# A three-layer decoder kernel: the row maxima split before their transpose, and casts, loads, clears and one projection moved to other slots

## The chip, the cores and the metric

The kernel runs on 1 core of one Trainium2 chip (trn2). The metric is the device time in microseconds (us), the median of repeated runs. The core's engines are named as the profile names them: PE (TensorE), DVE (VectorE), ACT (ScalarE), POOL (GpSimd) and SP (SyncE, which here only issues transfers).

## The reference, cut to what matters

```
def reference(x, ctx_512, ...):                      # x (8, 512, 256), ctx (8, 512, 128), 16 heads of 16
    x = x + attn(layernorm(x))                        # self-attention with rotary embedding   (A)
    x = x + xattn(layernorm(x), ctx_512)              # causal attention (B) + cross attention (C)
    x = x + moe(layernorm(x))                         # top-1 of 16 experts, capacity 256
    return x

# each attention, per batch and head:
    q, k = q * cos + rotate_half(q) * sin, ...        # A alone
    att = softmax(q @ k.T * scale)                    # 512 x 512; B masked above the diagonal
    y = att @ v
```

## The kernel before

The sequence of work is 24 attention passes: batch 0 to 7 of A, then B and C of each batch in turn. One pass is one *turn* of 32 *slots* (class `Body`, `SLOTS`), and the turns are numbered from 0 to 23; turns -2 and -1 only prepare. In a turn of kind A, B or C each of the five engines has its own instruction stream, and every stream walks through the same slots, in order, with semaphores between them. Turns 10 to 21 are a loop of six rounds over one B and one C turn; all others are written out. After the turns come the 16 experts, which the change doesn't touch.

A slot t does for two heads and one block of 128 rows or columns:

- *scores for the maxima*, 12 slots ahead (`LEAD`): PE computes q k' into PSUM tensor `psS` (3 banks, line 626, B adds the mask in lines 634 and 638), and DVE takes the negative row maximum of each bank with a TENSOR_REDUCE into `negmax` (line 1004). PE's next scores wait until DVE has freed the bank.
- *scores for the exponents*: PE computes k q' into `psK` (line 656), ACT takes the exponential into `probs` (line 852). The negative maximum is already in this product: two rows of `stack` beside q hold it as a high and a low half in f16.
- *values*: PE multiplies `probs` of three slots before with V into `psO` (line 603).

The maxima of four heads make a *group*; there are four groups in a turn. When its 16 columns are in `negmax` (128 partitions x 16), PE transposes them as float32 into `psM` (16 x 128, line 721), ACT writes the high half to `mrows` (line 883), DVE writes the low half to `mrows` (line 1072), and SP copies both to `stack` with two small transfers (line 496). PE's exponent scores need them from slot 8, 16 and 24 and from slot 0 of the next turn. The transposes stand in slots 5, 13, 21 and 29.

`psM` is one bank, and all side jobs of PE go through it in the order of `jobs()`: the transposes above, the transposes of x (`xT`), the projections of q and k for the pass after the next (`proj`, jobs 0 to 3, line 396), V, the output projection (`out`). A job waits until its predecessor's result has been read out of `psM` (`freed()`). With `nx2 == "B"` (turns 6, 8 and the even ones to 20) a projection is read twice: ACT writes the high half (line 876), and DVE one slot later, behind the two maxima of that slot, writes the low half (line 1065).

With `nx2 == "A"` (turns -2 to 5) a projection goes through the rotary embedding: ACT writes `rope_x` (line 871), SP swaps its partitions with a transfer (line 540), POOL multiplies by cos (line 1247) and sin (1251) and adds (1254), ACT casts the sum to f16 (line 889), POOL subtracts for the low half (1258), and SP stores both halves to `parts_scratch` in DRAM (line 544). The projections stand in slots 10, 14, 18 and 22; the cast and POOL's subtraction come 7 slots later, the store 8. POOL's multiplications by the reciprocal of the softmax sums (lines 1230 and 1234; from slot 6, with nx2 B from slot 9) wait for `recipB`, which SP loads at slot 5 (line 516).

SP brings the q and k of the next pass from `parts_scratch` into the free half of `stack` by eight loads (line 527, 1.5 MB together). In the kernel before they stand in slots 6, 7, 8, 9, 11, 12, 15 and 16 (`load_slots`), each behind a wait for PE's progress. Nine transfers of zeros to DRAM (`clear`, line 458; eight of 1 MB and one of 32 KB) are issued by SP in slots 19 and 27 of turns 1 to 5. All transfers of SP go through one queue, q1.

## Time and profile before

| | us |
|---|---|
| median of 3 runs (lowest, highest) | 1832.97 (1826.26, 1840.64) |
| the profiled execution's own time | 1832.97 |
| its span, first to last instruction | 1831.2 |
| its parts: up to turn 0, turns 0 to 7, turns 8 to 23, experts | 114, 512, 956, 250 |

The span is one profiled execution, and its own time is the median itself. A turn of kind A takes 64 to 69 us here, one of kind B 52 to 56 us, one of kind C 52 to 72 us.

### The profile page before, as it was taken

How to read it: one execution, taken by the hardware profiler on the slowest of the kernel's cores; microseconds unless marked ns; L12 is line 12 of the kernel's file. 1: busy time of each engine (PE TensorE's matmuls, PEld its weight loads, DVE VectorE, ACT ScalarE, POOL GpSimd, SP SyncE). 2: the span in 40 equal slices, each digit the busy share in tenths (PEclk: the TensorE clock that was granted, in tenths of full speed). 3: DMA queues.
4: the chain of work that ended last, by engine and by line, in shares of the span. 5: the costliest groups of instructions: out<-in, count | busy, mean ns of one | idle time of the engine just before them, and what ended most of it. 6: DMA issues, size and time to landing. Idle time of an engine off the chain costs nothing.

```text
span 1831.2 us, 37114 instructions
## 1 busy us (share of the span) xinstructions
PE 1441.5 (79%) x14304; PEld 647.5 (35%) x14304; DVE 1277.9 (70%) x2610; ACT 1040.1 (57%) x2086; POOL 495.4 (27%) x350
## 2 busy tenths in 40 slices
PE   3368877887888888887887888878878868529998
PEld 1122222222223342423433323324234232128897
DVE  2376776777778777786776866857868748426775
ACT  1137666766767667565665655655646646605553
POOL 3344434434510010202203022012021120233554
PEclk9769899989989999998998978979989988759999
DMA  3712333443332233331332233323422331318772
GB/s 89 186 53 76 98 95 113 108 96 103 90 80 62 62 79 79 83 92 45 84 90 75 59 93 79 71 69 81 98 54 68 91 68 38 126 39 275 269 267 72
DMA packets 115636, 176.17 MB, mean 96 GB/s; under 512 B 25121, under 2 KB 85127, under 8 KB 109832
## 3 DMA queue, kind: packets, MB, share of 16 engines
q1 hardware_dynamic: 107536, 158.89, 32.7%
q0 software_dynamic: 5888, 14.24, 2.3%
q8 instruction: 106, 1.74, 0.4%
q10 hardware_dynamic: 2048, 0.83, 0.2%
q14 instruction: 58, 0.48, 0.1%
HBM read 102.72 MB, written 51.18 MB: 84 GB/s over the span
## 4 chain that ended last, share of the span: by engine, by line
PE 47%; DVE 24%; DMA 7%; issue 6%; POOL 5%; SPq 5%; ACT 3%; another core or an unknown queue 2%; ACTq 0%; POOLq 0%; DVEq 0%
DVE negmax L1004 15%; PE psO L603 11%; PE psM L396 9%; PE psS L626 7%; PE psK L396 5%; PE psK L656 4%; PE psS L396 4%; DMA shared<-shared 3%; DMA stack<-mrows 3%; ACT probs L852 2%; PE psM L685 2%; DVE parts L1065 2%; POOL shared L1251 1%; DVE stats L952 1%
## 5 line engine op out<-in xcount | busy, mean ns | idle before, releaser
L1004 DVE TENSOR_REDUCE negmax<-psS 128x1 f32<-128x512 f32 (+3 forms) x1536 | 869.8, 614 | 312.9 <-PE psS L626 156.3
L852 ACT ACTIVATE probs<-psK 128x512 f32<-128x512 f32 (+3 forms) x1536 | 752.7, 543 | 471.1 <-PE psK L656 263.5
L603 PE MATMUL psO<-probs,V 128*32 128x256 f32 (+1 forms) x5632 | 473.4, 411 | 24.8 <-ACT U L844 17.8
L626 PE MATMUL psS<-stack 48*128 48x512 f16 (+3 forms) x1536 | 296.6, 383 | 157.9 <-DVE negmax L1004 136.6
L656 PE MATMUL psK<-stack 50*128 50x512 f16 (+3 forms) x1536 | 295.2, 381 | 39.7 <-DMA stack<-mrows 31.1
L626 PEld LDWEIGHTS psS<-stack 48*128 48x128 f16 x1536 | 75.1, 94 | 501.8 <-DVE negmax L1004 378.6
L603 PEld LDWEIGHTS psO<-probs,V 128*32 128x32 f32 x5632 | 116.2, 112 | 220.6 <-issue 148.2
L1230 POOL TENSOR_TENSOR shared<-packed,recipB 128x1024 f32<-128x1024 f32 x8 | 18.9, 2357 | 366.8 <-DMA recipB<-recip_scratch 366.8
L1209 POOL TENSOR_TENSOR rstd<-lnt,minus_half 128x4 f32<-128x4 f32 x24 | 24.7, 1028 | 299.6 <-DVE lnt L968 299.5
L656 PEld LDWEIGHTS psK<-stack 50*128 50x128 f16 x1536 | 78.8, 98 | 63.6 <-DMA stack<-mrows 38.5
L396 PE MATMUL psM<-xT,wx 128*128 128x512 f16 x288 | 73.0, 391 | 13.5 <-DVE parts L1065 5.7
L685 PE MATMUL psM<-consts,xn 128*128 128x128 f32 x192 | 41.7, 355 | 52.4 <-DVE xn L976 40.8
L1301 POOL DMA_INDIRECT out_dram<-stack,put_to x32 | 76.7, 2398 | 18.2 <-issue 9.2
L1230 POOL TENSOR_TENSOR recipB<-packed,recipB 128x1024 f32<-128x1024 f32 x16 | 39.1, 2446 | 146.6 <-DMA recipB<-recip_scratch 146.6
L396 PE MATMUL psM<-xT,shared 128*128 128x512 f16 x192 | 55.8, 434 | 22.5 <-DVE xT L1077 8.2
L876 ACT ACTIVATE parts<-psM,bias_qk 128x512 f16<-128x512 f32 x64 | 44.0, 688 | 41.1 <-PE psM L396 40.1
L1251 POOL TENSOR_TENSOR shared<-shared 128x512 f32<-128x512 f32 x32 | 40.6, 1270 | 88.4 <-DMA shared<-shared 88.3
L844 ACT COPY U<-psO 128x512 f32<-128x512 f32 x96 | 56.7, 591 | 10.1 <-remote 6.1
L634 PE MATMUL psS<-halves 64*128 64x128 bf16 x512 | 61.1, 235 | 0.0
L668 PE MATMUL psK<-halves 64*128 64x128 bf16 x512 | 57.5, 221 | 0.0
L1085 DVE SCALAR_TENSOR_TENSOR V<-psM,bias_v 128x256 f32<-128x256 f32 x96 | 36.2, 418 | 27.9 <-PE psM L396 27.7
L976 DVE TENSOR_SCALAR xn<-X,lnt,rstd 128x256 f32<-128x256 f32 x96 | 40.0, 459 | 21.7 <-POOL rstd L1209 21.7
(153 smaller groups left out, 1857.8 us busy)
## 6 DMA issues: line engine op xcount, KB each, us to landing
spare<-in_L_ffn_w_dram SPq DMA_DIRECT2D x32, 1024.0 KB, 5.8
parts_scratch<-parts SPq DMA_DIRECT2D x192, 128.0 KB
stack<-parts_scratch SPq DMA_DIRECT2D x96, 256.0 KB, 7.0
stack<-parts_scratch SPq DMA_DIRECT2D x96, 128.0 KB, 4.4
packed<-U SPq DMA_DIRECT2D x192, 64.0 KB
recipB<-recip_scratch SPq DMA_DIRECT2D x48, 256.0 KB
shared<-shared SPq DMA_DIRECT2D x64, 128.0 KB, 2.5
probs<-back_scratch POOLq DMA_DIRECT2D x16, 258.0 KB, 3.1
```

Of the source, the lines that this page charges most:

```text
L396: mm = nc.tensor.matmul(out, left(x, k), right(y, k), start=(k, x, y) == steps[0], stop=(k, x, y) == steps[-1])
L603: mm = nc.tensor.matmul(psO[32 * i:32 * i + 32, q0:q1], v_of(par)[:, kt, 2 * g + i % 2 + PAIRS * (i // 2), :], probs[:, (unit + i % 2) % P ...
L626: mm = nc.tensor.matmul(psS[:, banks[hh], 0:n], stack_of(par, 0)[rows, hp, qt * P:(qt + 1) * P], stack_of(par, 1)[rows, hp, 0:n], start=Tr ...
L634: nc.tensor.matmul(psS[:, banks[hh], n - P:n], unit_a[rows, :], mask_q[rows, :], start=False, stop=False, skip_group_check=True)
L656: mm = nc.tensor.matmul(psK[:, banks[hh], q0:T], stack_of(b.parity, 1)[rows, hp, kt * P:(kt + 1) * P], stack_of(b.parity, 0)[rows, hp, q0: ...
L668: mm = nc.tensor.matmul(psK[:, banks[hh], q0:q0 + P], unit_b[rows, :], mask_k[rows, :], start=False, stop=True, skip_group_check=True)
L685: mm = nc.tensor.transpose(psM[:, tt * P:(tt + 1) * P], xn[:, tt, j * P:(j + 1) * P], ident)
L852: nc.scalar.activation(probs[:, t % P_RING, i, q0:T], psK[:, S_BANKS[t][i], q0:T], ACT.Exp, scale=SM_SCALE / (1 if b.kind == "A" else WSCA ...
L1004: nc.vector.tensor_reduce(negmax[:, g % 2, at:at + 1], psS[:, S_BANKS[u // 2][j], 0:n], AX_X, ALU.max, negate=True).then_inc(s["max_done"], 1)
L1230: nc.gpsimd.tensor_tensor(attn_b if b.prev == "B" else recipB[:, :, :], packed[:, :, :], recipB[:, :, :], ALU.mult).then_inc(s["attn_mul"], 1)
L1251: nc.gpsimd.tensor_tensor(rope_s[:, j % 2, :], rope_s[:, j % 2, :], rope_cs[:, 1, :], ALU.mult).then_inc(s["rope_sin"], 1)
L1301: nc.gpsimd.indirect_dma_start(out=out_rows_dram, out_offset=bass.IndirectOffsetOnAxis(ap=put_to[:, c, st:st + 1], axis=0), in_=eo_sb[c][: ...
```

## The change

- The split of the maxima into halves moves ahead of the transpose. DVE does it in `mparts` (128 partitions, from SBUF to SBUF) with a TENSOR_SCALAR and a SCALAR_TENSOR_TENSOR in slots 4, 12, 20 and 28; PE transposes the f16 halves with four matmuls (8 x 512) in the same slots as before; ACT copies all of it to `mrows` with one instruction; DVE's step on `psM` is gone. The two small transfers take 4 partitions x 512 instead of 16 x 128.
- With nx2 A and a turn number from 0, ACT's cast and POOL's subtraction come 5 slots behind the projection instead of 7, and the store 6 instead of 8.
- With nx2 B the last projection moves from slot 22 to slot 20, which puts it ahead of the transpose of slot 21 instead of behind it.
- The eight loads stand in slots 6 to 9, two in each, without the wait for PE's progress.
- The nine clears are issued by POOL, in slots 10, 18 and 26 of turns 0, 5 and 6, without a wait.

```
-        self.load_slots = (6, 7, 8, 9, 11, 12, 15, 16) if kind else (2, 2, 3, 3, 4, 4, 5, 5)
-        (14, "proj", 0), (16, "proj", 1), (18, "proj", 2), (22, "proj", 3)      # nx2 B
+        (14, "proj", 0), (16, "proj", 1), (18, "proj", 2), (20, "proj", 3)
-        mrows = sb("mrows", [TT * GH, 2, P], F16)
+        mparts = sb("mparts", [P, TT, 2, GH], F16)
+        mrows = sb("mrows", [2 * GH, T], F16)
 sync:
-                    if 1 <= b.n <= 5 and t in (19, 27) and 2 * b.n + t // 27 < 11:
-                        sp.wait_ge(s["av_done"], b.at("av_done", b.av_count(t)))
-                        clear(2 * b.n + t // 27 - 2)
-                                             mrows[:, part, :]).then_inc(s[f"negmax_in_{g % 2}"], 16)
+                                             mrows[GH * part:GH * (part + 1), :]).then_inc(s[f"negmax_in_{g % 2}"], 16)
-                    if b.nxt and t in b.load_slots:
+                    first = 2 if b.n < 0 else 6
+                    if b.nxt and t in range(first, first + 4):
                         sp.wait_ge(s["parts_stored"], b.at("parts_stored"))
-                        if b.kind:
-                            sp.wait_ge(s["av_done"], b.at("av_done", b.av_count(t)))
-                            need(sp, s["lo_out"], b.at("lo_out", j - 1))
+                            if b.n < 0:
+                                need(sp, s["lo_out"], b.at("lo_out", j - 1))
-                        if t == slot + ((6 if b.n < 0 else 8) if b.nx2 == "A" else 2):
+                        if t == slot + (6 if b.nx2 == "A" else 2):
 tensor:
-                            mm = nc.tensor.transpose(psM[0:TT * GH, 0:P], negmax[:, g % 2, :], ident)
+                            pe.wait_ge(s["negmax_split"], b.at("negmax_split", k))
+                            mrow_ps = psM[:, 0:T // 2].bitcast(F16)
+                            for qt in range(TT):
+                                mm = nc.tensor.transpose(mrow_ps[0:2 * GH, qt * P:(qt + 1) * P],
+                                                         mparts[:, qt, :, :].rearrange("p s h -> p (s h)"), ident_h[:, :])
 scalar:
-                                nc.scalar.mul(mrows[:, 0, :], psM[0:TT * GH, 0:P], 1.0 / MSCALE).then_inc(s["negmax_hi"], 1)
-                        if name == "proj" and b.nx2 == "A" and t == slot + (5 if b.n < 0 else 7):
+                                nc.scalar.copy(mrows[:, :], psM[0:2 * GH, 0:T // 2].bitcast(F16)
+                                               ).then_inc(s["negmax_rows"], 1)
+                        if name == "proj" and b.nx2 == "A" and t == slot + 5:
 vector:
+                    if (b.kind and t in (4, 12, 20)) or (b.nxt and t == 28):
+                        view = negmax[:, g % 2, :].rearrange("p (h q) -> p q h", h=GH)
+                        nc.vector.tensor_scalar(mparts[:, :, 0, :], view, 1.0 / MSCALE, None, ALU.mult
+                                                ).then_inc(s["negmax_hi"], 1)
+                        dve.wait_ge(s["negmax_hi"], b.at("negmax_hi", k))
+                        nc.vector.scalar_tensor_tensor(out=mparts[:, :, 1, :], in0=view, scalar=1.0 / MSCALE,
+                                                       in1=mparts[:, :, 0, :], op0=ALU.mult, op1=ALU.subtract
+                                                       ).then_inc(s["negmax_split"], 1)
-                            nc.vector.scalar_tensor_tensor(out=mrows[:, 1, :], in0=psM[0:TT * GH, 0:P], scalar=1.0 / MSCALE,
-                                                           in1=mrows[:, 0, :], op0=ALU.mult, op1=ALU.subtract
-                                                           ).then_inc(s["negmax_rows"], 1)
 gpsimd:
+                    if b.n in (0, 5, 6) and t in (10, 18, 26):
+                        clear(3 * (0, 5, 6).index(b.n) + t // 8 - 1)
-                            if t == slot + (5 if b.n < 0 else 7):
+                            if t == slot + 5:
```

SP from slot 5 to slot 13 of turn 1 (kind A). The swap of partitions is `shared<-shared`, the loads are `stack<-parts_scratch`. Before:

```order
L516 DMA recipB<-recip_scratch 128x1x512 x2
L527 DMA stack<-parts_scratch 16x4096 x2
L527 DMA stack<-parts_scratch 32x4096 x2
L540 DMA shared<-shared 64x512 x2
L527 DMA stack<-parts_scratch 32x4096 x2
L496 DMA stack<-mrows 2x8x128 x2
```

And after:

```order
L505 DMA recipB<-recip_scratch 128x1x512 x2
L514 DMA stack<-parts_scratch 16x4096 x2
L514 DMA stack<-parts_scratch 32x4096 x4
L514 DMA stack<-parts_scratch 16x4096 x2
L528 DMA shared<-shared 64x512 x2
L485 DMA stack<-mrows 2x2x512 x2
```

All eight loads now stand ahead of the swap and of the maxima's transfer; before, four of them (768 KB) stood ahead of the swap and six ahead of the maxima.

DVE in slots 11 to 15 of a B turn, before:

```order
L1004 TENSOR_REDUCE negmax<-psS 128x1 x4
L1077 TENSOR_TENSOR xT<-psM,xT 128x512
L1004 TENSOR_REDUCE negmax<-psS 128x1 x2
L1072 SCALAR_TENSOR_TENSOR mrows<-psM,mrows 16x128
L1004 TENSOR_REDUCE negmax<-psS 128x1 x4
L1065 SCALAR_TENSOR_TENSOR parts<-psM,bias_qk,parts 128x512
```

And after:

```order
L995 TENSOR_REDUCE negmax<-psS 128x1 x4
L1005 TENSOR_SCALAR mparts<-negmax 128x4x4
L1008 SCALAR_TENSOR_TENSOR mparts<-negmax,mparts 128x4x4
L1076 TENSOR_TENSOR xT<-psM,xT 128x512
L995 TENSOR_REDUCE negmax<-psS 128x1 x6
L1070 SCALAR_TENSOR_TENSOR parts<-psM,bias_qk,parts 128x512
```

The split stands in slot 12, ahead of DVE's part of `xT`; the step behind the transpose is gone.

PE in slots 20 to 22 of a B turn, before:

```order
L668 MATMUL psK<-halves 128x128 x2
L603 MATMUL psO<-probs,V 32x128 x4
L626 MATMUL psS<-stack 128x512 x2
L656 MATMUL psK<-stack 128x256 x2
L664 MATMUL psK<-halves 128x64 x2
L668 MATMUL psK<-halves 128x128 x2
L721 MATMUL psM<-consts,negmax 16x128
L603 MATMUL psO<-probs,V 32x256 x4
```

And after:

```order
L656 MATMUL psK<-halves 128x128 x2
L396 MATMUL psM<-xT,wx 128x512 x6
L591 MATMUL psO<-probs,V 32x128 x4
L614 MATMUL psS<-stack 128x512 x2
L644 MATMUL psK<-stack 128x256 x2
L652 MATMUL psK<-halves 128x64 x2
L656 MATMUL psK<-halves 128x128 x2
L710 MATMUL psM<-ident_h,mparts 8x128 x4
L591 MATMUL psO<-probs,V 32x256 x4
```

The projection of six matmuls is now at the end of slot 20, and the transpose of slot 21 is the next job on `psM`.

## Rows read from the trace of the kernel before

**Rows 1.** The page's part 1, busy time, and part 4, the chain by line.
```profile
PE 1441.5 (79%) x14304; PEld 647.5 (35%) x14304; DVE 1277.9 (70%) x2610; ACT 1040.1 (57%) x2086; POOL 495.4 (27%) x350
...
DVE negmax L1004 15%; PE psO L603 11%; PE psM L396 9%; PE psS L626 7%; PE psK L396 5%; PE psK L656 4%; PE psS L396 4%; DMA shared<-shared 3%; DMA stack<-mrows 3%; ACT probs L852 2%; PE psM L685 2%; DVE parts L1065 2%; POOL shared L1251 1%; DVE stats L952 1%
```

**Rows 2.** The waits, whole span: total us, times, longest.
```profile
PEld psS L626 <- DVE negmax L1004: 378.6, 539, 6.5
```

**Rows 3.** The waits in turns 0 to 7, 113.7 to 571.8 us.
```profile
PE psK L656 <- DMA stack<-mrows: 23.7, 12, 4.5
```

**Rows 4.** Timeline, end of turn 4: start, us, engine, operation [idle before].
```profile
438.50 0.47 SPq L458 DMA_DIRECT2D back_scratch<-spare  x1
...
439.02 1.96 SPq L496 DMA_DIRECT2D stack<-mrows  x2
...
443.90 0.39 PE L656 MATMUL psK<-stack 50*128 50x512 f16 x2 [2.90 <-DMA stack<-mrows]
```

**Rows 5.** Timeline, scores of slots 1, 2, 20 and 21 of turn 4.
```profile
379.55 0.61 PE L626 MATMUL psS<-stack 48*128 48x512 f16 x2
...
381.53 0.61 PE L626 MATMUL psS<-stack 48*128 48x512 f16 x2
...
417.54 0.39 PE L626 MATMUL psS<-stack 48*128 48x512 f16 x2
...
418.77 0.39 PE L626 MATMUL psS<-stack 48*128 48x512 f16 x2
```

**Rows 6.** Windows, slots 8 to 13 of turn 4: last PEclk, DMA share, GB/s.
```profile
398.00:408.00 10.00, 9.02 (x83) 2.66 (x82) 8.06 (x15) 8.29 (x18) 3.59 (x2) 1.00 0.99 166
```

**Rows 7.** Timeline, the first rotary part of turn 4.
```profile
403.34 1.19 SPq L540 DMA_DIRECT2D shared<-shared  x2
...
409.28 1.28 POOL L1251 TENSOR_TENSOR shared<-shared 128x512 f32<-128x512 f32 x1 [2.48 <-DMA shared<-shared]
```

**Rows 8.** Timeline, ACT's exponentials of slot 15 of turn 4.
```profile
410.30 1.09 ACT L852 ACTIVATE probs<-psK 128x512 f32<-128x512 f32 x2 [0.42 <-PE psK L656]
```

**Rows 9.** Timeline, DVE beside POOL in turn -1.
```profile
47.74 1.27 POOL L1254 TENSOR_TENSOR shared<-shared,xn 128x512 f32<-128x512 f32 x1
48.21 0.82 DVE L958 TENSOR_TENSOR lnt<-stats 128x4 f32<-128x4 f32 x1
```

**Rows 10.** One line's instructions, L976: ns min/median/max.
```profile
L976 DVE TENSOR_SCALAR xn<-X,lnt,rstd x96: 310/405/1121, 21.6 to 1620.2; 128x256 f32<-128x256 f32 x96
```

**Rows 11.** Timeline, slot 12 of turn 16, kind B.
```profile
1127.11 2.35 POOL L1230 TENSOR_TENSOR recipB<-packed,recipB 128x1024 f32<-128x1024 f32 x1 [3.92 <-DMA recipB<-recip_scratch]
...
1128.00 0.49 DVE L1004 TENSOR_REDUCE negmax<-psS 128x1 f32<-128x128 f32 x2 [1.32 <-PE psS L638]
...
1129.54 2.35 POOL L1234 TENSOR_TENSOR recipB<-shared,recipB 128x1024 f32<-128x1024 f32 x1
```

**Rows 12.** Timeline, slots 19 to 24 of turn 14, kind B.
```profile
1013.86 0.74 DVE L1065 SCALAR_TENSOR_TENSOR parts<-psM,bias_qk,parts 128x512 f16<-128x512 f32 x1
1014.52 2.47 DVE L1004 TENSOR_REDUCE negmax<-psS 128x1 f32<-128x512 f32 x4
...
1015.25 0.39 PE L626 MATMUL psS<-stack 48*128 48x512 f16 x2 [0.81 <-DVE negmax L1004]
...
1017.24 1.47 PE L396 MATMUL psM<-xT,wx 128*128 128x512 f16 x6
...
1021.07 1.49 PE L396 MATMUL psM<-wp,attn 128*128 128x256 f16 x12 [0.56 <-DVE parts L1065]
```

**Rows 13.** Groups by line: busy us, mean ns of one, idle before.
```profile
L844 ACT COPY U<-psO 128x512 f32<-128x512 f32 x96 | 56.7, 591 | 10.1 <-remote 6.1 <-PE psO L603 3.7
...
L1072 DVE SCALAR_TENSOR_TENSOR mrows<-psM,mrows 16x128 f16<-16x128 f32 x96 | 25.7, 268 | 36.4 <-ACT mrows L883 29.5 <-issue 6.1
...
L883 ACT ACTIVATE mrows<-psM 16x128 f16<-16x128 f32 x96 | 24.3, 253 | 3.1 <-PE psM L721 3.1
...
L963 DVE TENSOR_SCALAR lnt<-lnt 128x4 f32<-128x4 f32 x24 | 3.9, 161 | 0.0
```

More of the change, by code:

```diff
@@ L98, in counts @@
         groups = (3 if run else 0) + (1 if prep else 0)
-        c["negmax_hi"] = c["negmax_rows"] = groups
+        c["negmax_hi"] = c["negmax_split"] = c["negmax_rows"] = groups
         c["negmax_in_0"] = 32 * ((1 if run else 0) + (1 if prep else 0))
@@ L168, in jobs @@
         if self.nx2 == "B":
-            out += [(9, "xT", 0), (11, "xT", 1), (14, "proj", 0), (16, "proj", 1), (18, "proj", 2), (22, "proj", 3)]
+            out += [(9, "xT", 0), (11, "xT", 1), (14, "proj", 0), (16, "proj", 1), (18, "proj", 2), (20, "proj", 3)]
         if self.nx2 == "C":
@@ L450, in load_weights @@
                 sp.dma_start(wg[:, :, :], a["L0_ffn_Wg"].rearrange("(k p) n -> p k n", p=P)).then_inc(w_in, 16)
-            rows_flat, back_flat = (d.rearrange("(p r) d -> p (r d)", p=P) for d in (rows_dram, back_dram))
-            def clear(k):
-                dst = rows_flat if k < 4 else back_flat
-                n = 2048 if k < 8 else 64
-                sp.dma_start(dst[:, 2048 * (k % 4 if k < 8 else 4):][:, 0:n], zeros[:, 0:n]).then_inc(rows_zero, 16)
             for b in stretches(sp, blocks):
@@ L518, in _ @@
                                          ).then_inc(s["recip_in"], 16)
-                    if b.nxt and t in b.load_slots:
+                    first = 2 if b.n < 0 else 6
+                    if b.nxt and t in range(first, first + 4):
                         sp.wait_ge(s["parts_stored"], b.at("parts_stored"))
-                        if b.kind:
-                            sp.wait_ge(s["av_done"], b.at("av_done", b.av_count(t)))
-                        for i in [i for i, slot in enumerate(b.load_slots) if slot == t]:
-                            qk, hh, at, (kept, n) = LOADS[i]
+                        for qk, hh, at, (kept, n) in LOADS[2 * (t - first):2 * (t - first) + 2]:
                             row = PART * hh + HD * at
@@ L1000, in _ @@
                         if u % (S_UNITS // NG) == 0:
-                            need(dve, s["negmax_rows"], b.at("negmax_rows", t // 8 if b.kind else 0))
+                            need(dve, s["negmax_split"], b.at("negmax_split", t // 8 if b.kind else 0))
                         dve.wait_ge(s["scores_q"], b.at("scores_q", k + 1))
@@ L1005, in _ @@
                                                 negate=True).then_inc(s["max_done"], 1)
+                    if (b.kind and t in (4, 12, 20)) or (b.nxt and t == 28):
+                        g = (t // 8 + 1) % NG
+                        k = t // 8 + 1 if b.kind else 1
+                        done = 2 * (t - 4) + 8 if b.kind else 16
+                        view = negmax[:, g % 2, :].rearrange("p (h q) -> p q h", h=GH)
+                        dve.wait_ge(s["max_done"], b.at("max_done", done))
+                        need(dve, s["negmax_rows"], b.at("negmax_rows", k - 1))
+                        nc.vector.tensor_scalar(mparts[:, :, 0, :], view, 1.0 / MSCALE, None, ALU.mult
[4 more added lines that the diff above has]
+                                                       ).then_inc(s["negmax_split"], 1)
                     if t == 5 and b.prev:
@@ L1068, in _ @@
                                 op0=ALU.add, op1=ALU.subtract).then_inc(s["lo_out"], 1)
-                        elif name == "negmax":
-                            k = j if b.kind and j else (4 if b.kind else 1)
-                            dve.wait_ge(s["negmax_hi"], b.at("negmax_hi", k))
-                            nc.vector.scalar_tensor_tensor(out=mrows[:, 1, :], in0=psM[0:TT * GH, 0:P], scalar=1.0 / MSCALE,
-                                                           in1=mrows[:, 0, :], op0=ALU.mult, op1=ALU.subtract
-                                                           ).then_inc(s["negmax_rows"], 1)
                         elif name == "xT":
@@ L1209, in rstd_of, with clear @@
                 nc.gpsimd.tensor_tensor(rstd[:, :], lnt[:, 6, :], minus_half[:, :], ALU.pow).then_inc(s["ln_rstd"], 1)
+            rows_flat, back_flat = (d.rearrange("(p r) d -> p (r d)", p=P) for d in (rows_dram, back_dram))
+            def clear(k):
+                dst = rows_flat if k < 4 else back_flat
+                n = 2048 if k < 8 else 64
+                nc.gpsimd.dma_start(dst[:, 2048 * (k % 4 if k < 8 else 4):][:, 0:n], zeros[:, 0:n]).then_inc(rows_zero, 16)
             for b in stretches(pool, blocks):
@@ L1214, in _ @@
                 for t in range(SLOTS):
+                    if b.n == 0 and t == 0:
+                        pool.wait_ge(spare_set, 2)
+                    if b.n in (0, 5, 6) and t in (10, 18, 26):
+                        clear(3 * (0, 5, 6).index(b.n) + t // 8 - 1)
                     if ln and t == b.ln_slot + 1:
```

2 lines of the change are left out of this document (removed).

## The prediction

> **What bounds the kernel now.** I read the page first: busy shares and the chain of work that ended last. No engine is full (PE 79%, DVE 70%, ACT 57%), and the chain is split between DVE's maxima (15%) and PE's many small lines [rows 1]. The list of waits says why: PE's scores wait for DVE's maxima 539 times, 379 us in all [rows 2]. So in most slots PE and DVE take turns over the three banks of `psS`: what delays either of them in a slot delays the turn, and what delays ACT, POOL or SP costs only where PE or DVE waits for it in the end.
>
> The waits of turns 0 to 7 alone then show another limit: PE's exponent scores stand 23.7 us, in 12 waits, for the small transfer of the maxima [rows 3]. The timeline at the end of turn 4 shows one: SP issues a clear of 1 MB at 438.50, the maxima's transfer at 439.02 behind it on the same queue, and PE starts at 443.90 after 2.90 idle [rows 4]. The next turn pays again. At the start of turn 4 the score matmuls of slots 1 and 2 take 0.61 us each and come 1.98 apart; in slots 20 and 21 they take 0.39 and come 1.23 apart [rows 5]. Those are the two levels of the granted clock (1.2 and 2.4 GHz), and the slow one followed PE's idle time: 0.75 us a slot.
>
> **A: turns 0 to 6, waits and clears (gain).** The clears leave SP, and the early store and cast leave its end of turn empty. I let 22 of the 23.7 us go [rows 3], and with each of six idle stretches two slots at the low clock: 6 x 2 x 0.75 = 9 [rows 5]. That is -31. It could be 0, if the transfer is late for other reasons: it then still waits for the halves to be made.
>
> **B: turns 0 to 5, the cast two slots earlier.** All eight loads now stand ahead of the swap, before it were four. That is 0.79 MB more, and from slot 8 the DMA engines are full already: share 0.99, 166 GB/s [rows 6]. 0.79 MB / 166 GB/s = 4.7 us. In turn 4 POOL's second product starts at 409.28, after 2.48 idle for the swap, and takes 1.28 [rows 7]; the sum behind it takes as long (1.27, the same line in [rows 9]), so it stands at 411.9. With 4.7 more it is 416.6. ACT's cast of job 0 now stands in slot 15, and in turn 4 ACT is through with that slot's exponentials at 411.39 [rows 8]. So ACT waits 5.2 us there, about 1 of which it was idle anyway: 4.2 late. Bounds: 0.5 (the loads start two slots earlier, and may be past when the swap comes) and 4.2; I take 3.5, near the worked one, in 6 turns: +21. For the other three jobs the loads are over, and the swap has five slots of 1.5 us or more; I count nothing. If they wait as well it is the last rival.
>
> **C: the clears on POOL.** Three each in turns 0, 5 and 6. They take DMA time beside the loads' and hold POOL's stream for their issue: +3 (0 to 6; a clear of 1 MB is 6.3 us at the rate of [rows 6], and only a part meets something urgent).
>
> **D: the split on DVE beside POOL.** The two new instructions read and write SBUF. In turn -1 a DVE operation of 128 x 4 started at 48.21 beside POOL's sum (47.74 to 49.01) and took 0.82 us, ending with POOL's [rows 9]; another of this size takes 0.161 on average [rows 13]. L976, with SBUF operands, goes from 405 ns in the median to 1121 [rows 10]. So such an operation waits until POOL's running instruction ends. DVE's maxima read PSUM and take 0.49 beside POOL, 2 x 128 columns [rows 11].
>
> The Trainium skill, SBUF — State Buffer, section Who interferes with whom, has the port pair that DVE and GpSimd share as an exclusive lock, held for a whole instruction. By that rule the slow L976 is a lock and not a lack of bandwidth, and both new instructions can be held; the durations in the trace agree. If only a part of the rate were lost, the split would cost some 0.2 us more, and the sum would be that of the first rival.
>
> In a B turn the split of slot 12 falls on POOL's two multiplications of 2.35 us. Turn 16: the maxima end at 1128.49, POOL is in L1230 until 1129.46 and in L1234 from 1129.54 to 1131.89 [rows 11]. The first operation ends with L1230, the second is caught by L1234: 3.4 us instead of 0.4. Behind it stand the part of `xT` and the maxima, and PE waits for both. In other B turns the slot meets POOL at another point; the least is one hit late in an operation (0.6), the most 3.4. I take one full operation, 2.4, in the 7 turns 8 to 20: +17 (4 to 24). In a C turn POOL has mostly begun earlier: 0.6 in 8 turns, +5 (0 to 8). In turns 0 to 5 the splits of slots 12 and 20 stand beside rotary operations of 1.27 [rows 9]; 1.5 of these a turn, 6 turns: +11 (0 to 15).
>
> **E: the loads in turns 6 to 22.** Two more of the loads (0.26 MB, 1.6 us at 166 GB/s) stand ahead of the maxima's transfer of slot 13. PE's need for that comes in slot 16, some 4 us on; it is tight in the turns where the swap traffic is gone and the slots are short: about three of them, +5 (0 to 10).
>
> **F: the projection to slot 20, eight turns.** In turn 14 DVE's low part ends at 1014.60 and frees `psM` [rows 12]. The projection (1.47) now starts there, so the scores of slot 21 come at about 16.75 instead of at 1015.25. DVE's low part of it (0.74) stands behind the maxima of slot 21 (0.62 each: 2.47 for four), and `psM` is free for the transposes of slot 21 only then: 16.75 + 0.4 + 1.3 + 0.74 = 1019.2, with nothing else for PE to pass by. The scores of slot 22 so start at about 1020.2; before, with the projection already done, `out` started at 1021.07 after 0.56 idle [rows 12], and now it starts at about 1023.4. That is 2.3 late. DVE gets ahead meanwhile, which takes PE's usual waits behind it (0.81, 0.56 [rows 12]) down by about 0.7: 1.6 in 8 turns, +13 (0 to 28).
>
> **G: the 96 groups elsewhere.** Gone are L1072, 25.7 us and 36.4 of idle ahead of it, nearly all for ACT [rows 13]. New are two operations at 0.161 [rows 13] and the gap between them, 0.4 together, against 0.27. ACT's copy of 8 x 512 costs as the copy of 128 x 512 does, 591 ns, against 253 [rows 13]: it is hidden, as ACT is idle 43% [rows 1], but `psM` is held 0.3 longer. PE has four f16 transposes for one f32. The waits of DVE behind ACT were in part in time that DVE had to spare, and its new wait for its own maxima costs little; I set all of it at 0 (-15 to +12).
>
> **Sum.** -31 + 21 + 3 + 17 + 5 + 11 + 5 + 13 + 0 = +44. The profiled execution's own time is 1832.97, which is also the median of the runs: 1833 + 44 = **1877 us**, +2.4%.
>
> **Rivals.**
> 1. *DVE is not held by POOL in the split.* For: the maxima are not held [rows 11], and the new operations are tiny. Against: [rows 9] is of the same tiny size. D goes (-33): 1844, within 1%.
> 2. *Faster: the A turns decide.* The idle PE and the low clock go, the swap gets through ahead of the cast, no lock is hit, and of F a third stays. -31 + 3 (B at its 0.5 in 6 turns) + 4 (F), with G at a quarter of its lower end, -4, and the rest at nothing: -28, so 1805. It decides if the transfer of [rows 4] really drops to some 2 us and if POOL's sum is there by slot 15. Against it stands the full DMA of [rows 6].
> 3. *Much slower: all four casts of a turn wait.* If ACT stands 2.2 us for each of the other three jobs of six turns too, +40; and the gain of A falls, since ACT's delay then sets the pace: 1877 + 40 = 1917. For: five slots at the high clock are 6.2 us [rows 5], and the chain swap, product, sum takes 403.34 to 411.9 in turn 4 [rows 7], more than that. Against: there the queue was full, later it is not.
>
> The Trainium skill, DMA: Bandwidth & Descriptors, section Queues, rings and completion order, says that each DMA engine takes turns between the queues that have work, packet by packet. By it a clear on POOL's queue no longer stands ahead of the maxima's transfer but takes a half of the engines beside it, which supports A and the small C; no row here shows a clear in another queue beside that transfer.
>
> **Chances.** Forecast 0.48 (own range 1852 to 1900; 0.03 of it within 1%), rival 1 0.25 (0.18 within 1%, 0.05 slower, 0.02 faster), rival 2 0.14, rival 3 0.13. About 1% is what a measurement of this kernel can tell from no change. Faster by more: 0.02 + 0.14 = 0.16. Within: 0.03 + 0.18 = 0.21. Slower: 0.45 + 0.05 + 0.13 = 0.63. The range takes in the first two cases and most of both outer ones: 1818 to 1920.
>
> **What would show it.** A: in turns 0 to 6 the exponent scores' wait for the maxima's transfer falls from 23.7 to under 5 us, and S of slots 1 and 2 comes every 1.3 us. B: ACT is idle 3 to 5 us ahead of its cast in slot 15, releaser POOL's sum. D: the second instruction of the split shows 1 to 2.4 us in slot 12 of B turns, and 0.2 elsewhere. F: PE is idle about 2 us ahead of the transposes of slot 21, released by DVE's low part. I am wrong if the split is always short and slot 21 has no such wait (then 1840 or less), or if ACT waits for POOL in every fourth slot of the A turns (then above 1900).

## The result, and the profile after

The changed kernel takes 1890.23 us (median of 4 runs, 1886.75 to 1897.54), the kernel before beside it 1835.56 (1826.26 to 1840.64). The ratio is 1.0315, 95% interval 1.0257 to 1.0372: slower by 3%, as forecast in sign, and 13 us above the forecast 1877. The profiled execution took 1904.67 us (span 1902.9), 14 above the median and in the slower of the two states that such runs show, so its rows are somewhat long as a whole.

The page after, busy time and the chain by line:

```profile
PE 1480.1 (78%) x14592; PEld 667.4 (35%) x14592; DVE 1314.7 (69%) x2706; ACT 1077.6 (57%) x2086; POOL 501.4 (26%) x359
...
DVE negmax L995 14%; PE psO L591 12%; PE psM L396 11%; PE psS L614 8%; PE psK L396 5%; PE psK L644 4%; DMA shared<-shared 3%; PE psS L396 3%; DMA stack<-mrows 2%; DVE parts L1070 2%; PE psM L673 2%; ACT probs L842 2%; DVE stats L943 1%; DVE mparts L1005 1%
```

The shares are those of before [rows 1]: no engine has become full. The time has gone into waits. The lengths of the turns, from one profiled execution of each kernel, are worked out from the starts of ACT's exponentials in slot 0:

| turns | before, us | after, us | difference |
|---|---|---|---|
| 0 to 5 (A) | 393.7 | 396.4 | +2.7 |
| 6 and 7 (A) | 118.3 | 120.3 | +2.0 |
| 8 to 20, kind B (7) | 383.1 | 433.9 | +50.8 |
| 9 to 21, kind C (7) | 469.5 | 483.1 | +13.6 |
| 22 and 23 | 103.2 | 111.0 | +7.8 |

In the B turns 3.8 us are in slots 13 to 15 and 3.1 in slots 20 to 23, per turn. In the A turns nearly nothing seems to happen, but there gains and losses cancel. By slots, a turn from 0 to 5 loses 3.1 us in slot 15, 1.6 in slot 18, 1.6 in slot 21 and 0.6 in slot 13; it gains 2.7 in slot 31, 1.9 in slots 0 to 2, and most of the rest in slots 23 to 30. The waits after, 113 to 573.3 us, are those of turns 0 to 6, and so are those of [rows 3] (turn 7 ends later):

```profile
POOL shared L1262 <- DMA shared<-shared: 36.1, 9, 6.7
ACT parts L880 <- POOL shared L1265: 17.4, 6, 4.0
...
PE psK L644 <- DMA stack<-mrows: 6.0, 5, 1.7
```

PE's wait for the maxima's transfer fell from 23.7 to 6.0 us [rows 3], and ACT got a new one: six casts wait 17.4 us for POOL's sum, five of them in slot 15 of turns 1 to 5. The chain behind the longest of them, turn 4 (timeline; POOL's second product, ACT's cast in slot 15):

```profile
405.83 1.27 POOL L1262 TENSOR_TENSOR shared<-shared 128x512 f32<-128x512 f32 x1 [6.70 <-DMA shared<-shared]
```
```profile
408.47 0.62 ACT L880 CAST parts<-shared 128x512 f16<-128x512 f32 x1 [3.97 <-POOL shared L1265]
```

POOL stands 6.70 us for the swap, where it stood 2.48 [rows 7]: 4.2 us more, where the prediction had 4.7 for the four more loads ahead of it. Run 4 takes the burst away, and slot 15 gives back 2.8 of its 3.1 us.

Slot 12 of turn 12, kind B, timeline:

```profile
905.12 2.34 POOL L1245 TENSOR_TENSOR recipB<-shared,recipB 128x1024 f32<-128x1024 f32 x1
...
905.57 1.93 DVE L1005 TENSOR_SCALAR mparts<-negmax 128x16 f16<-128x16 f32 x1
...
907.53 0.18 DVE L1008 SCALAR_TENSOR_TENSOR mparts<-negmax,mparts 128x16 f16<-128x16 f32 x1
907.62 0.68 DVE L1076 TENSOR_TENSOR xT<-psM,xT 128x512 f16<-128x512 f32 x1
...
908.36 0.33 PE L710 MATMUL psM<-ident_h,mparts 128*8 128x128 f16 x3 [2.20 <-DVE xT L1076]
...
909.63 2.74 PE L396 MATMUL psM<-xT,wx 128*128 128x512 f16 x6
```

DVE's first operation starts at 905.57 and ends at 907.50, 0.04 us behind POOL's (907.46). The second slips through at its own 0.18. Behind both stands DVE's part of `xT`, and PE waits 2.20 us for that. The next six matmuls then take 2.74 instead of 1.47 [rows 12]. The granted clock of these 4 us is 0.64, between the two levels of 0.5 (1.2 GHz) and 1.0 (2.4 GHz): the larger part of the stretch ran at the low one (windows: PE busy and its instructions, four more engines, PEclk, DMA share, GB/s):

```profile
905.00:908.40 3.40, 1.20 (x31) 0.72 (x24) 3.20 (x6) 1.35 (x5) 2.38 (x2) 1.00 0.81 152
908.40:912.40 4.00, 4.00 (x32) 1.47 (x34) 1.59 (x4) 1.02 (x3) 0.00 (x0) 0.64 0.10 25
```

So here a hold of 1.9 us on DVE also costs PE some 1.3 us at the low clock behind it. That is not so in every turn: of the seven B turns from 8 to 20 the six matmuls take 2.74 us in turns 12, 16 and 18, 2.06 and 1.83 in turns 8 and 10, and 1.47 in turns 14 and 20; in the kernel before they take 1.47 in all seven. Over all turns the two operations of the split show (ns, least, median, most):

```profile
L1005 DVE TENSOR_SCALAR mparts<-negmax x96: 164/165/2224, 103.8 to 1633.3; 128x16 f16<-128x16 f32 x96
```
```profile
L1008 DVE SCALAR_TENSOR_TENSOR mparts<-negmax,mparts x96: 178/179/1194, 104.0 to 1633.5; 128x16 f16<-128x16 f32 x96
```

Of these 192 operations 27 take over 0.3 us, and 26 of the 27 end 0.03 us behind an operation of POOL. In the B turns the first one is held in slot 12 of six turns out of eight.

And slot 21 of the same turn, PE ahead of the transposes:

```profile
927.06 0.33 PE L710 MATMUL psM<-ident_h,mparts 128*8 128x128 f16 x3 [1.84 <-DVE parts L1070]
```

1.84 us of idle, released by DVE's low part of the projection: "about 2" was expected.

### The profile page after: what moved, and what is told of

The parts are those of the page before. It is cut to its first block, busy times and chain, and to the rows that moved or that the text cites. A ratio compares the mean times of both kernels' runs of the same rounds, so it can differ in the third digit from the quotient of the medians.

```text
span 1902.9 us, 37674 instructions
## 1 busy us (share of the span) xinstructions
PE 1480.1 (78%) x14592; PEld 667.4 (35%) x14592; DVE 1314.7 (69%) x2706; ACT 1077.6 (57%) x2086; POOL 501.4 (26%) x359
## 4 chain that ended last, share of the span: by engine, by line
PE 50%; DVE 24%; issue 7%; DMA 7%; ACT 4%; POOL 3%; another core or an unknown queue 2%; SPq 2%; ACTq 0%; POOLq 0%; DVEq 0%
DVE negmax L995 14%; PE psO L591 12%; PE psM L396 11%; PE psS L614 8%; PE psK L396 5%; PE psK L644 4%; DMA shared<-shared 3%; PE psS L396 3%; DMA stack<-mrows 2%; DVE parts L1070 2%; PE psM L673 2%; ACT probs L842 2%; DVE stats L943 1%; DVE mparts L1005 1%
## 5 line engine op out<-in xcount | busy, mean ns | idle before, releaser
L591 PE MATMUL psO<-probs,V 128*32 128x256 f32 (+1 forms) x5632 | 488.1, 416 | 24.2 <-ACT U L834 14.9
L614 PE MATMUL psS<-stack 48*128 48x512 f16 (+3 forms) x1536 | 301.9, 389 | 136.7 <-DVE negmax L995 112.1
L644 PE MATMUL psK<-stack 50*128 50x512 f16 (+3 forms) x1536 | 300.5, 387 | 52.0 <-DMA stack<-mrows 24.7
L591 PEld LDWEIGHTS psO<-probs,V 128*32 128x32 f32 x5632 | 123.8, 113 | 212.6 <-issue 139.5
L710 PE MATMUL psM<-ident_h,mparts 128*8 128x128 f16 x384 | 38.6, 225 | 73.8 <-DVE parts L1070 28.6
L396 PE MATMUL psM<-xT,wx 128*128 128x512 f16 x288 | 79.9, 419 | 13.5 <-DVE parts L1070 8.2
L873 ACT COPY mrows<-psM 8x512 f16<-8x512 f16 x96 | 54.5, 568 | 50.2 <-PE psM L710 45.8
L396 PE MATMUL psM<-xT,shared 128*128 128x512 f16 x192 | 66.6, 501 | 15.1 <-DVE xT L1076 8.0
L710 PEld LDWEIGHTS psM<-ident_h,mparts 128*8 128x8 f16 x384 | 20.9, 86 | 101.1 <-DVE parts L1070 33.5
```

What stands on the lines that cost most here:

```text
L396: mm = nc.tensor.matmul(out, left(x, k), right(y, k), start=(k, x, y) == steps[0], stop=(k, x, y) == steps[-1])
L591: mm = nc.tensor.matmul(psO[32 * i:32 * i + 32, q0:q1], v_of(par)[:, kt, 2 * g + i % 2 + PAIRS * (i // 2), :], probs[:, (unit + i % 2) % P ...
L614: mm = nc.tensor.matmul(psS[:, banks[hh], 0:n], stack_of(par, 0)[rows, hp, qt * P:(qt + 1) * P], stack_of(par, 1)[rows, hp, 0:n], start=Tr ...
L644: mm = nc.tensor.matmul(psK[:, banks[hh], q0:T], stack_of(b.parity, 1)[rows, hp, kt * P:(kt + 1) * P], stack_of(b.parity, 0)[rows, hp, q0: ...
L710: mm = nc.tensor.transpose(mrow_ps[0:2 * GH, qt * P:(qt + 1) * P], mparts[:, qt, :, :].rearrange("p s h -> p (s h)"), ident_h[:, :])
```

## The experiments

Twelve kernels: first the changed kernel with one part undone, then the kernel before with one part done (two in run 8), then three that measure a cause. A "theory" or "rival" with a number is that of the run's own expectation. "Undo" and "do" below mean the hunks of the diff above. The ratios are to the kernel before.

**1. The split undone.** `negmax` is transposed in f32 again, with ACT's and DVE's steps on `psM`.

```
-  nc.vector.tensor_scalar(mparts ...); nc.vector.scalar_tensor_tensor(mparts ...)      # slots 4, 12, 20, 28
+  nc.scalar.mul(mrows[:, 0, :], psM ...); nc.vector.scalar_tensor_tensor(mrows[:, 1, :], psM ...)
```

> The changed kernel with the maxima split behind the transpose again, as before (ACT high half, DVE low half from PSUM); all else as changed. Theory 1 (the split of slot 12 is held by POOL's multiplications, and PE's transposes, xT and the low clock follow): turns 8 to 20 of kind B lose the 3.8 us that slots 13 to 15 gained (27 us), turns of kind C 1.5 each (10), the A turns some 6 together in slot 20: about 1850 us against 1890. Rival 2 (the split is neutral, since it also took away DVE's 36 us of waits behind ACT, and the loss is in the projection and the A turns): 1885 to 1895.

1880.09 us, ratio 1.0264 (1.0213 to 1.0316): only 0.5% came back. Both expectations missed. Slots 13 and 14 of the B turns gave back their 2.9 us, but slot 15 took 2.6. PE now waits for the maxima's transfer (waits, 625 to 1550 us, turns 8 to 21 and what of the next turns falls in: this kernel, then the changed one, then the one before):

```profile
PE psK L643 <- DMA stack<-mrows: 26.6, 12, 5.5
```
```profile
PE psK L644 <- DMA stack<-mrows: 7.8, 7, 2.0
```
```profile
PE psK L656 <- DMA stack<-mrows: 5.6, 3, 5.3
```

A second delay had been running beside the first: the transfer issued behind the burst of loads.

**2. The projection undone** (slot 20 back to 22).

```
-  (18, "proj", 2), (20, "proj", 3)]
+  (18, "proj", 2), (22, "proj", 3)]
```

> The changed kernel with the last projection of nx2 B in slot 22 again. Theory 1 (the projection holds psM, and PE stands about 2 us ahead of the transposes of slot 21): slots 20 to 23 give back 3 us in 8 turns, 24 us: about 1866. Rival 2 (the wait only moves: PE then stands at slot 22 or DVE later, so that the loss stays): 1883 to 1892.

1870.21 us, 1.0235 (1.02 to 1.0269): 0.8% or 15 to 20 us came back, and slots 20 and 21 of the B turns give back 1.2 and 1.6 us. Theory 1.

**3. The early cast undone.**

```
-  t == slot + 5        # ACT's cast, POOL's subtraction; store at slot + 6
+  t == slot + 7        # store at slot + 8
```

> The changed kernel with ACT's cast and POOL's subtraction 7 slots behind the rotary projections again, the store 8. Theory 1 (ACT waits for POOL's sum in slot 15 of turns 1 to 5, and slots 19, 21 in part): 4 us in five turns come back, less what the later store costs at the end of the turn (nothing, as the clears are away): about 1868. Rival 2 (the early cast gains at the end of the turn as much as it costs in slot 15): 1885 to 1895. Rival 3 (all four casts wait): 1850 or less.

1893.17 us, 1.0347 (1.0312 to 1.0382): not faster. Rival 2: of a turn from 0 to 5 slot 15 gave back 3.0 us, slot 18 1.5, and the end of the turn took 2.6 (slots 29 and 31), slots 13 and 21 the rest. The early cast gains at the end of the turn about what it costs in slots 15 and 18.

**4. The loads undone** (slots 6, 7, 8, 9, 11, 12, 15, 16 behind PE's progress).

> The changed kernel with the eight loads in slots 6, 7, 8, 9, 11, 12, 15 and 16 behind PE's progress again. Theory 1 (0.79 MB of loads ahead of the swap make POOL's sum of the first rotary part late, and the maxima's transfer of slot 13 late in 3 or 4 turns): 3 to 4 us in turns 1 to 5 and 5 us elsewhere come back: about 1870. Rival 2 (the cast waits for POOL's own chain, with the loads in either place): 1885 to 1892.

1860.03 us, 1.0147 (1.0067 to 1.0228): 30 us came back, more than theory 1 gave. The two profiled executions lie 51 us apart, and of these 51 are 17 in turns 0 to 5, 24 in the B turns and 11 in the C turns.

**5. The loads alone,** in the kernel before.

```
-  if b.nxt and t in b.load_slots:      # and the wait for av_done
+  if b.nxt and t in range(6, 10):      # two a slot, no wait
```

> The kernel before with the changed loads alone: all eight in slots 6 to 9, without a wait for PE. Theory 1 (the burst fills SP's queue, and the maxima's transfer of slot 13 stands behind it for 6 to 7 us; PE stands 2 to 5 us ahead of slot 16 in the B turns): 3.5 us in eight turns of kind B, 0.8 in C, some 2 in five A turns: about 1868 against 1830. Rival 2 (the burst costs only where the transfer is already late through the split or the projection): 1840 or less.

1861.06 us, 1.0182 (1.0105 to 1.0258). Theory 1 roughly in size (30 us, against 38), not in place: by the profiles 4 us are in turns 0 to 5, 5 in the B turns and 19 in the C turns (slot 15, +2.1 us each, against +0.6 in a B turn). Turn 17, timeline: SP's issue in slot 13, and PE in slot 16.

```profile
1204.94 1.14 SPq L495 DMA_DIRECT2D stack<-mrows  x2
```
```profile
1214.34 0.61 PE L653 MATMUL psK<-stack 50*128 50x512 f16 x2 [4.22 <-DMA stack<-mrows]
```

Two transfers of 4 KB are usable 9.4 us after their issue. In turn 15 SP issues all eight loads in 3.89 us; in the same turn of the kernel before it issues six in 5.2 us and the last two 10 us later (timelines, this kernel and the one before):

```profile
1066.38 3.89 SPq L524 DMA_DIRECT2D stack<-parts_scratch  x8
```
```profile
1050.13 2.86 SPq L527 DMA_DIRECT2D stack<-parts_scratch  x5
...
1055.01 0.31 SPq L527 DMA_DIRECT2D stack<-parts_scratch  x1
...
1065.23 1.93 SPq L527 DMA_DIRECT2D stack<-parts_scratch  x2
```

The page's list of DMA issues ends with the median us from issue to landing. For the loads of 128 KB, here and in the kernel before:

```profile
stack<-parts_scratch SPq DMA_DIRECT2D x96, 128.0 KB, 7.4
```
```profile
stack<-parts_scratch SPq DMA_DIRECT2D x96, 128.0 KB, 4.4
```

**6. The split alone,** in the kernel before.

> The kernel before with the changed split alone. Theory 1 (DVE's first operation of the split is held by POOL's multiplication in slot 12, for 1 to 2 us, and xT, the transposes and the clock follow): 2.5 us in the B turns, 1.3 in the C turns, nothing gained elsewhere: about 1855. Rival 2 (what it saves in DVE's waits behind ACT pays for it): 1825 to 1838.

1859.24 us, 1.0175 (1.0106 to 1.0244): theory 1, its 1855 nearly met. The profiled execution is the shortest of the four (1850.27 us), 17 us above that of the kernel before: 17 us more in the B turns, 3 in the C turns, none in turns 0 to 5 (there slots 13 and 21 lose 3.3 us a turn, and the others give it back). The low clock behind the hold is rare here. In turn 12 PE waits 1.63 us for `xT`, and the six matmuls behind it take their 1.47:

```profile
883.48 0.33 PE L723 MATMUL psM<-ident_h,mparts 128*8 128x128 f16 x3 [1.63 <-DVE xT L1089]
...
884.73 1.47 PE L397 MATMUL psM<-xT,wx 128*128 128x512 f16 x6
```

**7. The clears alone,** in the kernel before.

```
-  sp.dma_start(dst ..., zeros ...)          # SP, slots 19 and 27 of turns 1 to 5
+  nc.gpsimd.dma_start(dst ..., zeros ...)   # POOL, slots 10, 18, 26 of turns 0, 5, 6
```

> The kernel before with the clears on POOL in turns 0, 5 and 6 alone. Theory 1 (the clears ahead of the maxima's transfer in SP's queue make the waits at the ends of turns 1 to 5, and the low clock in slots 0 to 2 follows): slots 31 and 0 to 2 give back about 4 us in five turns: about 1810. Rival 2 (the transfer is late because SP still waits for the last rotary store, 8 slots behind the projection, whatever the clears): 1825 to 1832.

1825.85 us, 0.998 (0.9936 to 1.0025): nothing that can be told in the whole, and its 1810 is missed. From 113.5 to 560 us, turns 0 to 5 and most of 6, PE's wait for the maxima's transfer is still 18.9 us, and POOL's wait for the swap is as long as before (this kernel, then the one before).

```profile
POOL shared L1252 <- DMA shared<-shared: 70.9, 23, 5.5
PE psK L645 <- DMA stack<-mrows: 18.9, 10, 4.5
```
```profile
POOL shared L1251 <- DMA shared<-shared: 67.7, 24, 5.4
```

But the same total hides a shift, which says that the clears do matter. At the ends of turns 1 to 4, where they are gone, the wait falls from 20.1 to 7.4 us (178 to 446 us in the kernel before, 182 to 437 in this one):

```profile
PE psK L656 <- DMA stack<-mrows: 20.1, 10, 4.5
```
```profile
PE psK L645 <- DMA stack<-mrows: 7.4, 6, 1.9
```

At the ends of turns 0 and 5, where POOL now issues a clear in slot 26, PE's last wait grows from 1.71 and 1.83 to 3.60 and 4.47 us. Turn 5 in this kernel, timeline:

```profile
496.40 0.59 POOL L1206 DMA_DIRECT2D back_scratch<-spare  x1
...
497.81 2.61 SPq L485 DMA_DIRECT2D stack<-mrows  x2
...
503.28 0.61 PE L645 MATMUL psK<-stack 50*128 50x512 f16 x2 [4.47 <-DMA stack<-mrows]
```

And in the kernel before, where this turn has no clear at its end:

```profile
503.89 1.16 SPq L496 DMA_DIRECT2D stack<-mrows  x2
...
506.62 0.61 PE L656 MATMUL psK<-stack 50*128 50x512 f16 x2 [1.83 <-DMA stack<-mrows]
```

From issue to use that is 5.5 against 2.7 us, although the clear is in another queue; with a clear just ahead in its own queue the transfer took 4.9 [rows 4]. In one execution of each, turns 1 to 4 together are 13 us shorter than before, and turns 0 and 5 are 11 us longer.

**8. The early cast and the clears,** in the kernel before.

> The kernel before with the clears on POOL and the cast, subtraction and store of the rotary parts two slots earlier; loads, split and projection as before. Theory 1 (with the loads paced, POOL's sum is there in slot 15, so the early cast costs nothing, and both causes of the wait at the end of the A turns are away): slots 31 and 0 to 2 give back 4.5 us in six turns: about 1805. Rival 2 (the cast waits for POOL's chain also with paced loads): slot 15 costs 3 us more in five turns, and the time is about 1820. Rival 3 (the early cast gains what the clears on POOL do not): it is 10 us or more below the run with the clears alone.

1795.48 us, 0.9827 (0.976 to 0.9894): faster than both kernels. Rival 3: with the early cast comes what the moved clears alone do not bring. Same stretch:

```profile
POOL shared L1253 <- DMA shared<-shared: 10.7, 11, 2.0
...
PE psK L646 <- DMA stack<-mrows: 3.8, 5, 1.1
ACT parts L879 <- POOL shared L1256: 2.9, 5, 1.4
```

With paced loads the early cast hardly waits: 2.9 us in all, against 17.4 in the changed kernel.

**9. The early cast alone,** in the kernel before.

> The kernel before with the cast, POOL's subtraction and the store two slots earlier alone; the clears stay on SP. Theory 1 (the late cast is the whole cause: SP's next swap stands in the queue behind a store that waits for POOL, and POOL behind the cast; the clears did nothing by themselves, 0.998): about 1800, as with the clears moved too (1795). Rival 2 (the two only work together, since a clear of 1 MB ahead of the maxima's transfer takes over as the cause): 1815 to 1830.

1798.76 us, 0.9798 (0.9761 to 0.9835), as fast as run 8 within what can be told. Theory 1 holds for the time: the early cast is enough by itself. POOL's waits for the swap:

```profile
POOL shared L1252 <- DMA shared<-shared: 14.4, 9, 2.2
```

In the code SP's swap of job j + 2 stands behind the store of job j in the same slot, and the store waits for POOL's subtraction, which waits for ACT's cast 7 slots behind the projection. Two slots earlier, the store is out of the way. SP's own waits for POOL's subtraction show it (SP's waits, 113.7 to 571.8 us of the kernel before, then 113.2 to 535.6 us, turns 0 to 6, of this one):

```profile
SPq L544 <- POOL parts L1258: 76.8, 17, 7.0
```
```profile
SPq L545 <- POOL parts L1259: 37.4, 18, 6.5
```

It also sets when the clear goes out. In turn 4 of the kernel before SP stands at the store of slot 26 until 437.17, issues the clear of slot 27 at 438.50, and the maxima's transfer 0.52 us behind it [rows 4]. In the same turn of this kernel the clear, still on SP, is 5.8 us ahead of the transfer, and PE does not wait:

```profile
405.55 0.33 SPq L458 DMA_DIRECT2D back_scratch<-spare  x1
...
411.39 1.15 SPq L496 DMA_DIRECT2D stack<-mrows  x2
```

That the store's place is the link, and not the cast's or the subtraction's, was not tried by itself.

**10 and 11. POOL's long operations cut,** without the split (the control) and with it. Both leave out most of the division by the softmax sums:

```
-  nc.gpsimd.tensor_tensor(..., packed[:, :, :], recipB[:, :, :], ALU.mult)
+  nc.gpsimd.tensor_tensor(..., packed[:, :, 0:8], recipB[:, :, 0:8], ALU.mult)      # and the addition likewise
```

> The kernel before with POOL's multiplication by the reciprocals and the addition behind it cut from 1024 to 16 columns (2 x 8), so that the rest of the attention is not normalised. It has no split on DVE, so POOL's long operations hold nothing there by theory 1 and by rival 2: 1820 to 1830, some us less where the output projection waited for POOL. It is the control of the next run.

> The kernel before with the changed split alone, and POOL's multiplication and addition cut to 16 columns as in the control. Theory 1 (the split costs because POOL's running operation holds DVE's SBUF operation of slot 12): that operation takes 0.16 us in all B and C turns, slots 13 and 14 lose nothing, and the run is within 8 us of its control, where the split alone cost 28. Rival 2 (the split costs through its place ahead of xT, its longer chain on psM and ACT's longer copy, with or without POOL): 20 us or more above the control.

The control takes 1832.35 us, 0.9969 (0.9935 to 1.0003), with the split 1838.16, 0.9993 (0.9963 to 1.0023). The split costs 4 to 6 us where POOL's operations are short, and 28 where they are long. Theory 1, for POOL's long operations: its rotary ones are left as they were, and in slot 20 of the A turns they still hold the split. DVE's first operation in turns 8 to 23 with POOL's long operations (run 6), and with the short ones:

```profile
L1018 DVE TENSOR_SCALAR mparts<-negmax x63: 165/165/2002, 629.2 to 1578.7; 128x16 f16<-128x16 f32 x63
```
```profile
L1018 DVE TENSOR_SCALAR mparts<-negmax x62: 160/165/174, 638.5 to 1573.3; 128x16 f16<-128x16 f32 x62
```

**12. The loads, with the maxima's transfer in another queue.** Run 5, but ACT issues the two transfers of slot 13 at the start of slot 14.

```
-  sp.dma_start(stack_of(...)..., mrows[:, part, :])
+  act.wait_ge(negmax_rows ...); act.dma_start(stack_of(...)..., mrows[:, part, :])      # t == 14
```

> The kernel before with the changed loads alone, and the two maxima transfers of slot 13 issued by ACT at the start of slot 14 instead of by SP, so that they stand in another queue than the loads. Theory 1 (the transfer waits behind the loads in SP's queue): it lands 2 to 3 us after its issue, PE does not stand for it at slot 16, and of the 30 us that the loads alone cost 20 or more come back: 1830 to 1842, with up to 5 us for ACT's issuing. Rival 2 (the DMA engines are full, whatever the queue): 1855 to 1865, and PE still stands for the transfer.

1890.17 us, 1.0318 (1.0272 to 1.0365): 25 to 29 us worse than run 5. Theory 1 fails: out of SP's queue the transfer is no sooner there. Rival 2 holds for the wait, not for the time; what makes it worse is not told apart (the issue comes a slot later, and ACT issues it ahead of its exponentials). Turn 8, timeline, ACT's queue and PE:

```profile
662.15 1.14 ACTq L815 DMA_DIRECT2D stack<-mrows  x2
```
```profile
670.65 0.60 PE L653 MATMUL psK<-stack 50*128 50x512 f16 x2 [5.27 <-DMA stack<-mrows]
```

The DMA queues of 662.2 to 668.4 us, then of 668.4 to 669.6 (packets, MB, share of the engines):

```profile
q1 hardware_dynamic: 171, 0.59, 75.3%
```
```profile
q10 hardware_dynamic: 36, 0.01, 5.1%
```

For 6.2 us behind its issue ACT's queue (q10) got no packet through while SP's (q1) got 171; 64 of these are pieces of 8 KB, which take 1.0 us each. The last piece of 8 KB starts at 668.57, the first packet of q10 at 668.67. So it is not enough to take a small transfer out of the queue: by this trace the loads hold the engines.

## Why the prediction was right, and where it was not

Sign and size hold: +44 us was forecast, +3.15% of 1833 is 58. That the sum comes so near is in part luck, as its terms show: the loads were put far too low and the split, in this company, too high.

- **A and B, the A turns.** The prediction had -31 for the waits, +21 for the cast, +3 and +11 for the rest: +4; turns 0 to 5 show +2.7 in one execution of each. PE's waits for the maxima's transfer went from 23.7 to 6.0 [rows 3], a few us less than the 22 taken, and slots 0 to 2 gained 1.9 us a turn where 1.5 was taken for the low clock. The cast waits 16.2 us in slot 15 of five turns, where 21 in six was forecast. "For the other three jobs I count nothing" was wrong: the early cast costs 1.6 us a turn in slot 18, and 1.1 without the burst (run 9). A named both the clears and the early store as the gain. Both have a part (run 7 in turns 1 to 4, run 9), but the early cast, subtraction and store are enough: 2.0% alone, and the clears moved beside them add nothing that can be told (run 8). Where the clears went they cost what they had saved (run 7).
- **C, clears on POOL:** +3 forecast. In the kernel before the moved clears alone come to 0.998, which holds a gain of 13 us in turns 1 to 4 and a loss of 11 in turns 0 and 5; in the changed kernel, with the early cast, PE's last wait is 1.27 us in turn 0 and none in turn 5.
- **D, the split beside POOL: right in mechanism, a part in its form.** B, C and A turns were given 33 us, and the split alone costs 1.75%, 32 us (19 to 45). Runs 10 and 11 show that most of the price is POOL's long operations'. That the second operation is caught as well in slot 12 was wrong: there only the first one is held (up to 2.2 us); in turn 12 no operation of POOL runs any more when the second starts. The +11 for the A turns is not in their length: what slots 13 and 21 lose, others give back (run 6). What the term left out is the low clock behind PE's wait, in five B turns out of seven in the changed kernel, in one (turn 18) in run 6.
- **E, the loads: mis-sized, and this is the term that was furthest off.** It counted 0.26 MB more ahead of the transfer in three turns, +5, for turns 6 to 22. The loads alone cost 1.8%, 33 us (19 to 47), 24 of it in the B and C turns by the profiled executions, which lie 25 us apart, and undoing them gives back 30, of which by the profiles only a third is in the A turns, where B had its share. The pace was the point: without the wait for PE all eight are issued in 3.9 us, the landing of the 128 KB loads goes from 4.4 to 7.4 us (run 5), and the small transfer issued meanwhile is late.
- **F, the projection:** +13 forecast, 15 to 20 measured, with the predicted idle of about 2 us at its place (1.84). Without the 0.7 us that DVE was to give back the term would have been 18.
- **G, the rest of the groups:** 0 forecast; 4 to 6 us in runs 10 and 11, which still hold the A turns' splits in slot 20.

Single parts do not add up. Alone they are worth -37 (cast), -4 (clears), +33 (loads), +32 (split) and, from the undoing, +15 to 20 (projection): about +42. Together they make +58. The early cast gives 2.0% alone and 0.3% in company, the split costs 1.75% alone and 0.5% in company. For the split run 1 shows why: it and the loads delay the same place. For the cast the burst is a part: it brings the waits of slot 15. It is not all, as run 4, with paced loads, takes 380 us for turns 0 to 5, and run 9 takes 361; slot 21, where the split is held, is one place more. A run with the cast and the loads alone was not made.

Of the rivals, the first (no hold by POOL) is refuted by runs 10 and 11. The second needed the swap ahead of the cast; with paced loads that is how it goes in the A turns (run 8, 1795). But it also needed the hold and the projection to cost next to nothing, and the changed kernel with paced loads takes 1860 (run 4), not its 1805. The third (all four casts wait) did not come: six waits of ACT in turns 0 to 6, where it had four in each of six turns.

The Trainium skill, SBUF — State Buffer, section Who interferes with whom, states that the port pair which DVE and GpSimd share is an exclusive lock, held for a whole instruction. This case's traces agree: 165 ns become up to 2224, the end is that of POOL's operation, and in turns 8 to 23 of run 11, where that is short, no first operation takes more than 174. From the Trainium skill, DMA: Bandwidth & Descriptors, section Queues, rings and completion order, the prediction took that the engines take turns between queues, and made of it "a half of the engines beside it". The same section says that an engine changes queues only after a whole packet, typically of some 9 to 17 descriptors. A piece of 8 KB takes about 1 us of one engine at the 134 GB/s of all 16 seen in turn 8 of run 12 (8 KB x 16 / 134 GB/s), so by that figure, as an estimate, a whole packet of such pieces can hold a small transfer for 9 us and more. The 6.2 us of run 12, and the 5.5 against 2.7 us beside POOL's clear in run 7, fit that and speak against the half; where a packet ends is not seen in these traces.

```profile
656.00:662.00 6.00, 5.86 (x87) 2.80 (x83) 4.82 (x11) 3.94 (x11) 2.44 (x2) 0.84 1.05 134
```

## What to carry to other kernels

Ask of every bulk transfer what small, urgent transfer is issued while it lands, and pace it behind the consumer's progress; another queue for either of them did not help here (runs 7 and 12). When a wait stands behind an instruction in a queue, ask also why that one came so late: the clear cost some 2 us where it went out 0.5 us ahead of the transfer, and nothing where it went out 5.8 us ahead (run 9). And when moving a part changes nothing in the total, look at the turns that it left and those that it went to (run 7: -13 and +11 us). And try parts both ways, alone and undone, since two delays at one place hide each other: the early cast alone (1799 us) beats the kernel before by 2%, and was worth nothing in the changed one.

## What the runs showed of the hardware that was not expected

- A transfer of 4 KB in ACT's queue got no packet through for 6.2 us while SP's queue, with 8 KB pieces under way, got 171 (run 12).
- A clear of 1 MB in POOL's queue, issued 1.4 us ahead, took a transfer of 4 KB in SP's queue from 2.7 to 5.5 us between issue and use (turn 5, run 7 against the kernel before).
- Of two DVE operations on SBUF 0.03 us apart, beside POOL operations of 2.35 us, the first took up to 2224 ns and the second, in slot 12 of the changed kernel, always 0.18 us: only the first met POOL's running operation there. In slot 20 of the A turns, beside the rotary operations, the second was held too (1194 ns).
- ACT's copy of 8 x 512 f16 from PSUM takes 568 ns, near to the 591 of 128 x 512 f32 [rows 13].
- After 2.20 us of PE idle the granted clock was 0.64 over the next 4.0 us, and six matmuls took 2.74 us instead of 1.47; after 1.63 us at the same place in run 6 they took 1.47.
